# Another order of values, transposes, exponentials and copies in a software-pipelined attention loop

**Profiler page.** How to read it: one execution, slowest core, us unless ns; L and a number is a source line. 1 busy time by engine, 2 the same in 40 slices (tenths; PEclk the granted TensorE clock), 3 DMA queues, 4 the chain that set the end, 5 groups by cost and what they waited for, 6 DMA issues and landing times.

```text
span 369.6 us, 8377 instructions
## 1 busy us (share of the span) xinstructions
PE 315.9 (85%) x2823; PEld 256.1 (69%) x2830; DVE 242.9 (66%) x721; ACT 174.5 (47%) x476; POOL 96.7 (26%) x189
## 2 busy tenths in 40 slices
PE   0992795889999998899969989899699988999483
PEld 0882795667799875677968857678697665789232
DVE  1639368448858777588268874785477775775893
ACT  1535465576621655566104655663116636660361
POOL 3007041035511013255110113453010133550121
PEclk9998596999999999999989999999989999999875
DMA  8974300010000001000000002000000010000001
GB/s 228 340 247 179 114 2 0 3 32 2 3 0 3 3 2 46 23 4 3 2 2 0 0 7 56 8 0 1 3 0 0 1 46 22 0 1 2 0 0 36
DMA packets 14543, 13.09 MB, mean 35 GB/s; under 512 B 5232, under 2 KB 13856, under 8 KB 14512
## 3 DMA queue, kind: packets, MB, share of 16 engines
q1 hardware_dynamic: 13016, 10.75, 9.3%
q10 hardware_dynamic: 1496, 1.98, 1.8%
HBM read 10.21 MB, written 1.34 MB: 31 GB/s over the span
## 4 chain that ended last, share of the span: by engine, by line
PE 54%; issue 17%; DVE 8%; POOL 6%; ACT 4%; DVEq 0%; POOLq 0%; ACTq 0%
PE bank_ad L898 10%; PE y_ps L1145 6%; PE pt_ps L898 6%; PE pt_ps L1123 4%; PE s_ps L950 4%; PE y_ps L1148 4%; PE s_ps L917 3%; PE pt_ps L917 3%; PE s_ps L1103 3%; PE bank_ad L1103 2%; PE pt_ps L1124 2%; POOL wo_lo L732 1%; POOL late L722 1%; DVE amax L1276 1%; POOL p_txt_n L749 1%
## 5 line engine op out<-in xcount | busy, mean ns | idle before, releaser
L749 POOL TENSOR_TENSOR p_txt_n<-late,row_inv 128x256 f32<-128x256 f32 x64 | 39.2, 613 | 58.3 <-DVE row_inv L1394 58.3
L840 ACT ACTIVATE late<-s_ps,neg_max 128x164 f32<-128x164 f32 x64 | 24.9, 393 | 22.9 <-DVE neg_max L1388 22.9
L1404 DVE COPY late<-pt_ps 128x256 f32<-128x256 f32 x64 | 26.3, 411 | 7.4 <-PE pt_ps L1124 6.7
L1145 PE MATMUL y_ps<-pt_img,v_bd 72*64 72x164 f32 x256 | 30.3, 315 | 0.0
L849 ACT ACTIVATE y_hi<-y_ps 128x328 fp32r<-128x328 f32 x32 | 14.2, 445 | 31.1 <-PE y_ps L1148 31.1
L840 ACT ACTIVATE late<-bank_ad,neg_max 128x164 f32<-128x164 f32 x64 | 24.8, 398 | 6.0 <-DVE neg_max L1388 6.0
L1123 PE MATMUL pt_ps<-ident,p_txt_n 128*128 128x128 f32 x128 | 25.9, 291 | 1.5 <-POOL p_img_n L749 1.2
L721 POOL TENSOR_TENSOR amax<-amax,w_coef 128x1 f32<-128x1 f32 (+1 forms) x12 | 2.3, 190 | 90.9 <-DVE late L1280 90.9
L1388 DVE TENSOR_REDUCE neg_max<-s_ps 128x2 f32<-128x328 f32 x32 | 15.9, 496 | 14.2 <-PE s_ps L1108 14.0
L1148 PE MATMUL y_ps<-late,v_txt 128*64 128x128 f32 x256 | 24.9, 272 | 0.0
L1415 DVE TENSOR_TENSOR y_lo<-y_ps,y_hi 128x328 fp32r<-128x328 f32 x32 | 15.8, 493 | 10.9 <-ACT y_hi L849 10.9
(11 more groups left out here) (185 smaller groups left out, 928.9 us busy)
## 6 DMA issues: line engine op xcount, KB each, us to landing
v_bd<-v_img SPq DMA_DIRECT2D x16, 72.0 KB
h_all<-in_txt ACTq DMA_DIRECT2D x2, 512.0 KB, 12.4
qkv_nat<-in_L_attn_w_q SPq DMA_DIRECT2D x1, 1024.0 KB, 14.2
qkv_nat<-in_L_attn_w_k SPq DMA_DIRECT2D x1, 1024.0 KB, 9.5
qkv_nat<-in_L_attn_w_v SPq DMA_DIRECT2D x1, 1024.0 KB, 11.7
late<-in_L_ffn_w_gate SPq DMA_DIRECT2D x1, 1024.0 KB, 5.4
late<-in_L_ffn_w_up SPq DMA_DIRECT2D x1, 1024.0 KB, 8.0
late<-in_L_ffn_w_down SPq DMA_DIRECT2D x1, 1024.0 KB, 10.8
```

Of the source, the lines that this page charges most:

```text
L749: ins = nc.gpsimd.tensor_tensor(dst[:, j % NQ, :, :], probs[:, j % NP, :, cols], row_inv[:, j % NP, :].unsqueeze(2).to_broadcast([P, 2, co ...
L840: ins = nc.scalar.activation(probs[:, j % NP, h, :], score_banks[j % 2][:, h, 0:T], ACT.Exp, bias=neg_max[:, j % NP, h:h + 1], accum_out=r ...
L1145: nc.tensor.matmul(out[rows, :], v_bd[:, s, p, e, :], pt_img[:, j, :], start=True, stop=False, skip_group_check=True)
L1404: nc.vector.tensor_copy(pt_txt[:, k % NT, :], pt_ps[:, k % 2, 0:2 * P])
```

**Old kernel.**

- time, median of 3: 367.4 us (366.63 to 370.16)
- the profiled execution's own time: 371.37 us
- its span: 369.6 us
- mean granted TensorE clock: 0.948
- busy over the span: PE, PEld, DVE, ACT, POOL: 85%, 69%, 66%, 47%, 26%
- attention of the second unit, 153 to 180 us: PE, DVE, ACT, POOL busy: 25.57, 20.17, 15.36, 12.86 us of 27
- granted TensorE clock in that stretch: 1.00
- chain that ended last: PE, issue, DVE, POOL, ACT: 54%, 17%, 8%, 6%, 4%

**Computes.**

```python
h = _L0_tok_ref(x, L0_tok_W, L0_tok_b)
h = jnp.concatenate([h, txt], axis=1)
h = h + _L0_attn_ref(_layernorm(h, axis=-1), w_q, w_k, w_v, w_o)
h = h + _L0_ffn_ref(_layernorm(h, axis=-1), w_gate, w_up, w_down)

def _L0_attn_ref(x_q, w_q, w_k, w_v, w_o):
    q = jnp.einsum('ntc,hdc->nhtd', x_q, w_q)
    k = jnp.einsum('ntc,hdc->nhtd', x_q, w_k)
    v = jnp.einsum('ntc,hdc->nhtd', x_q, w_v)
    a = jnp.einsum('nhtd,nhsd->nhts', q, k) / math.sqrt(q.shape[3])
    a = jnp.where(causal_forbidden[None, None], -jnp.inf, a)
    a = jax.nn.softmax(a, axis=3)
    y = jnp.einsum('nhts,nhsd->nthd', a, v).reshape(a.shape[0], t, -1)
    return y @ w_o
```

**Patch.** On TensorE values of turn i-2 come ahead of transposes of turn i-1. On ScalarE the exponentials of a turn come ahead of y_hi, and y_hi belongs to turn i-2, no longer to turn i-3. On VectorE the order in a turn becomes: two row maxima, two inverses, y_lo of turn i-2, then both pairs of copies of turn i-1; the inverses stood between the copies before. The loops of ScalarE and VectorE are one turn shorter. Waits, buffers and shapes are the same.

```diff
--- before.py
+++ after.py
@@ -843,13 +843,13 @@
                         ins.then_inc(exp_done, 1)
 
                     def turn(i):
-                        if i >= 3:
-                            g = i - 3
+                        if i < TURNS:
+                            exps(2 * i)
+                            exps(2 * i + 1)
+                        if i >= 2:
+                            g = i - 2
                             act.wait_ge(y_full, unit.after(TURNS, g + 1))
                             nc.scalar.activation(y_columns(y_hi, g), y_bank(g), ACT.Copy).then_inc(y_hi_ready, 1)
-                        if 0 < i < TURNS:
-                            exps(2 * i)
-                            exps(2 * i + 1)
 
                     if not unit:
                         for step in LAST_PLAN:
@@ -884,7 +884,7 @@
                             nc.scalar.activation(v_txt[:, t - 1, cols], v_banks[half], ACT.Copy).then_inc(a_free, 1)
                         between(PAIRS + n)
                     between(GAPS)
-                    for i in range(1, TURNS + 3):
+                    for i in range(1, TURNS + 2):
                         turn(i)
 
                 for_passes(act, one_pass)
@@ -1159,12 +1159,12 @@
                             project(unit, 1, range(0, 6))
                         else:
                             project(unit, 1, range(6, PAIRS))
+                        if i >= 2:
+                            values(2 * i - 4)
+                            values(2 * i - 3)
                         if 1 <= i <= TURNS:
                             transposes(2 * i - 2)
                             transposes(2 * i - 1)
-                        if i >= 2:
-                            values(2 * i - 4)
-                            values(2 * i - 3)
 
                     for n, t in enumerate(V_ORDER):
                         for half in range(2):
@@ -1409,16 +1409,16 @@
                         if i < TURNS:
                             row_max(2 * i)
                             row_max(2 * i + 1)
-                        if i >= 3:
-                            g = i - 3
+                            row_inverse(2 * i)
+                            row_inverse(2 * i + 1)
+                        if i >= 2:
+                            g = i - 2
                             dve.wait_ge(y_hi_ready, unit.after(TURNS, g + 1))
                             nc.vector.tensor_tensor(y_columns(y_lo, g), y_bank(g), y_columns(y_hi, g).bitcast(F32),
                                                     ALU.subtract).then_inc(y_lo_ready, 1)
-                        for k in (2 * i, 2 * i + 1):
-                            if 2 <= k < STEPS + 2:
-                                copies(k - 2)
-                            if k < STEPS:
-                                row_inverse(k)
+                        if i <= TURNS:
+                            copies(2 * i - 2)
+                            copies(2 * i - 1)
 
                     for p in range(PAIRS):
                         dve.wait_ge(d_full, unit.after(D_JOBS, D_AT["q", p]))
```

**Predicted.** A closed VectorE and ScalarE loop, 4.30 us a turn against 3.05, was to replace TensorE as the limit: about 29.6 against 21.4 us a pass, taken as 7 to 8, 30 us over four passes, giving 397 us, range 386 to 414.

**Outcome.** The kernel now needs 4.9% more time.

The changed kernel takes 385.4 us (median of 4 runs, 385.11 to 389.83) against 367.63 us of the kernel before (366.63 to 370.16) on the same chip: a ratio of 1.0493, 95% interval 1.0412 to 1.0574, some 18 us slower. The forecast had the direction, but its 397 us is 11.6 us too high and the measured time lies 0.6 us under its range.

A forecast was written before the change was run, and what follows sets the result against it.

The forecast's parts named there:

- TensorE sets the pace before: In each pass's attention stretch before the change, TensorE is the limit: busy 95% of 153 to 180 us, 3.05 us a turn.
- A closed loop through VectorE and ScalarE replaces it: In attention turns, maxima, exponentials, y_hi, y_lo and copies precede the next maximum: 4.30 us against TensorE's 3.05 us.
- The loop's length: One attention turn: maxima and exponentials 2.16 us, y_hi 0.45, y_lo 0.49, two pairs of copies 1.20, sum 4.30 us.
- Seven turns lengthened and a tail unchanged: Per attention pass: a first turn and six turns of 4.3 us, about 29.6 us against 21.4; tail stays near 4.5 us.
- The first turn and the yardstick: First attention turn has no y part, 3.36 us plus some 0.4 for filling; turns before the change taken as 3.05 us.
- TensorE's order given no term in the sum: Values ahead of transposes give GpSimd about 1.1 us more, a wait worth only 0.2 to 0.5 us in some turns.
- The forecast's other side: Next maxima slip in anyway; TensorE loses waits and issue gaps, 0.2 us in 28 turns: 361 us; faster by over 1% 0.03.
- A fall of TensorE's clock: In the attention stretch TensorE's load falls to about two thirds; should its granted clock fall, turns lengthen, so the range reaches up.
- From the sum to 397 us: About 29.6 us against 21.4 us a pass, taken as 7 to 8 us a pass and 30 us over four passes.

**Why the prediction had the cause right and the size wrong.**

The main cause of the 18 us is that VectorE's and ScalarE's new orders close a loop that is longer than TensorE's work. Attention of a pass runs in eight turns, 0 to 7, of two steps each. In each turn VectorE takes two row maxima, then waits for that turn's exponentials to make the inverses, then for y_hi to make y_lo, then copies the transposes, and only then takes the next maxima. One round is 3.98 us, and TensorE's round was 2.97 to 3.13 us. With these two engines' orders alone the kernel took 386.38 us; with TensorE's order alone, 362.0 us. With y_hi and y_lo put back where they were, the inverses still ahead of the copies, it took 371.08 us. By the lengths of the attention stretches the inverses ahead of the copies cost 8.2 us in all and the y part 14.2 us, and TensorE's order gives back 4.4 us.

- **TensorE sets the pace before: right.** With its order alone changed, all its work still lay end to end, at 2.97 us in each of turns 3 to 6.
- **A closed loop through VectorE and ScalarE replaces it: right.** The chain of the trace after holds no TensorE instruction in steady turns, and putting VectorE's copies back ahead of the inverses, with y_lo last, gave 365.13 us with everything else of the change in place.
- **The loop's length, forecast 4.30 us: wrong by 0.32 us a turn.** The terms were recorded durations laid end to end, but on one engine the next instruction starts before the recorded end of the one ahead. From maximum to y_hi it is 2.02 us start to start, not 2.16; y_hi to y_lo 0.49, not 0.45; y_lo holds VectorE 0.41 us, not 0.49; the four copies hold it 1.06 us, not 1.20, which was a span with an inverse in it and the last copy's tail. Over turns 2 to 6 this is 1.6 us a pass. The Trainium skill, Perfetto Trace Analysis, Optimizing Scalar/DVE Operations, puts VectorE's data-access overhead at about 60 ns an instruction on SBUF and about 125 ns on PSUM, and says that the profile shows about twice that, since the half that acknowledges the write overlaps the next instruction. The trace agrees in kind: two maxima recorded at 0.48 us, which read PSUM and write SBUF, start 0.40 us apart, an overlap of 0.08 us.
- **Seven turns lengthened and a tail unchanged: wrong, 1.9 us a pass.** The forecast let the last turn grow by 1.25 us like the others. From that turn's first maximum to the last y_lo the traces show 9.05 us before and 8.42 us after, shorter by 0.6. Behind those maxima comes over 2 us of output projection, TensorE work that needs neither the new exponentials nor the copies. With VectorE's and ScalarE's orders alone TensorE did it while VectorE worked through its queue, and the stretch grew by only 0.4 us, to 9.44 us. TensorE's order took the other 1.0 us off.
- **The first turn and the yardstick: two small misses that partly cancel.** Turn 1 grew from 2.33 to 3.36 us, 1.03 us and not 0.7. Turns 2 to 6 took 3.16 us on average before, not 3.05, since turn 2 takes 3.63 us, and the four turns that were read stand behind it; over five turns that is 0.6 us.
- **TensorE's order given no term in the sum: wrong, 1.0 us a pass.** This is the 1.0 us of the tail just named and not a further one; in steady turns the loop sets the pace and the order changes nothing. Without the loop the waits for GpSimd do go, and the turns run at an even 2.97 us. The forecast's other side, with no loop, was 361 us (367.4 less 28 turns of 0.2 us is 361.8), and the kernel with that one move took 362.0 us. That closeness is partly luck: the stretches give 4.4 us and not 5.6.
- **A fall of TensorE's clock: did not come.** TensorE was busy 82% of the stretch, not two thirds, and the granted clock stayed at 1.00.
- **From the sum to 397 us: rounded down.** The terms give 29.6 - 21.4 = 8.2 us a pass, 33 us in all and 400 us. The forecast went on with 7 to 8 us and 30 us, so its own terms missed by more than its 397 us did.

Together: the terms 8.2 us a pass, measured 4.5. Turns 2 to 6 explain 6.25 - 4.10 = 2.15 us of the gap (1.6 by the loop's length, 0.6 by the yardstick), the last turn with the tail 1.25 + 0.63 = 1.9, and turn 1 takes back 0.3.

**What to carry to other kernels.**

When an in-order engine's queue is rearranged, write down for each engine what its first instruction of the next round stands behind, follow the waits until the path closes, and compare that round with the busiest engine's work: reciprocals of 0.17 us each, moved ahead of the copies, cost 8.2 us here (by the stretches, with y left where it was), because they carried a wait for another engine with them. Put instructions that wait for this round's results last, and those whose inputs are old first. Measure such a round start to start from rows, and price the first and last rounds apart, because work that was limiting there can hide the new loop.

**What the runs showed that was not expected.**

Two row maxima of 0.48 us in a row start 0.40 us apart, a y_lo of 0.50 us is followed by a copy 0.41 us later, and a y_hi starts 0.12 us ahead of the recorded end of the accumulator read before it on ScalarE (169.73 against 169.85 us).

Executions differ by up to 5 us ahead of the first attention stretch, while the stretches themselves repeat to 0.1 us. Most of that is there early: ScalarE's first xt_hi starts at 39.19 us in the trace before, 40.04 after, 36.05 with TensorE's order alone and 35.53 with y put back a turn, in code that is the same in all four. What sets it stays open. So the totals of single runs of this kernel tell less than its stretches.
